# Attention: another order of the pieces whose row maxima are taken

## What was changed

The list of maxima pieces is put in another order: of row block 1, the four unmasked halves (c == 1, 384 columns) come ahead of the four masked ones (c == 0, 512 columns). They stand at positions 8 to 15. The pieces themselves, their number and the list of exponential pieces stay as they are.

```diff
         MAXES, EXPS = bank_pieces(True), bank_pieces(False)
+
+        MAXES = [p for p in MAXES if p[0] == 0] + [p for p in MAXES if p[0] == 1 and p[1] == 1] + [p for p in MAXES if p[0] == 1 and p[1] == 0] + [p for p in MAXES if p[0] > 1]
         NM, NE_ = len(MAXES), len(EXPS)
```

## What the kernel has to compute

```python
attn = jnp.einsum('bhqd,bhkd->bhqk', q, k) * scale
attn = attn + _build_alibi_bias(H, T)      # -slope * |k - q|, and -inf for k < q
attn = jax.nn.softmax(attn, axis=-1)
out = jnp.einsum('bhqk,bhkd->bhqd', attn, v)
```

## Where the time went without the edit

| what | value |
|---|---|
| median of three runs | 4118.69 us |
| the profiled execution's own time | 4122.41 us |
| its span | 4120.7 us |
| TensorE busy (PE) | 3310.0 us, 80% |
| VectorE busy (DVE) | 3544.2 us, 86% |
| ScalarE busy (ACT) | 2318.5 us, 56% |
| GpSimd busy (POOL) | 2624.8 us, 64% |

### One profiled run, no edit

How to read it: one execution, slowest core, us unless ns; L and a number is a source line. 1 busy time by engine, 2 the same in 40 slices (tenths; PEclk the granted TensorE clock), 3 DMA queues, 4 the chain that set the end, 5 groups by cost and what they waited for, 6 DMA issues and landing times. The chain is left out here.

```text
span 4120.7 us, 61159 instructions
## 1 busy us (share of the span) xinstructions
PE 3310.0 (80%) x21708; PEld 1528.5 (37%) x21708; DVE 3544.2 (86%) x5829; ACT 2318.5 (56%) x4302; POOL 2624.8 (64%) x2459
## 2 busy tenths in 40 slices
PE   5979999999994999999666877777777777776467
PEld 2633333333332555555322322322232222322166
DVE  5768888888854999999459999999999999999967
ACT  5626666666673344444356666666666666666422
POOL 1102322323231888888369999999999999998723
PEclk8979999999996999999888888888888888887689
DMA  4894555565623111111111222212222222221132
GB/s 140 283 190 63 79 80 82 81 86 73 89 32 86 35 44 45 44 47 31 30 49 58 65 64 65 61 47 68 69 65 64 65 68 60 68 56 54 42 95 85
DMA packets 274957, 299.58 MB, mean 73 GB/s; under 512 B 35583, under 2 KB 205686, under 8 KB 274646
## 3 DMA queue, kind: packets, MB, share of 16 engines
q1 hardware_dynamic: 274654, 295.68, 31.6%
HBM read 210.22 MB, written 84.51 MB: 72 GB/s over the span
## 5 line engine op out<-in xcount | busy, mean ns | idle before, releaser
L1725 POOL TENSOR_TENSOR d_dBu<-d_dtu,d_Bn 128x1024 f32<-128x1024 f32 x512 | 1219.0, 2418 | 0.1
L1560 ACT ACTIVATE d_dA<-d_dt,d_decay 128x512 f32<-128x512 f32 x1024 | 690.6, 687 | 398.7 <-DVE d_h L1808 396.6
L750 ACT ACTIVATE b_P<-b_pT 128x512 f32<-128x512 f32 (+1 forms) x1120 | 570.2, 575 | 310.6 <-PE b_pT L656 307.7
L1808 DVE TENSOR_TENSOR_SCAN d_h<-d_dA,d_last_h,d_dBu 128x512 f32<-128x512 f32 x512 | 616.8, 1262 | 15.3 <-ACT d_dA L1560 12.5
L1808 DVE TENSOR_TENSOR_SCAN d_h<-d_dA,d_dBu 128x512 f32<-128x512 f32 x512 | 585.9, 1201 | 40.3 <-ACT d_dA L1560 38.9
L783 DVE CUSTOM_DVE_ANT_0 b_pS<-b_pS,mask_qk 128x512 f32<-128x512 f32 (+1 forms) x768 | 501.6, 687 | 57.6 <-PE b_pS L666 52.5
L628 POOL TENSOR_SCALAR_AFFINE_SELECT b_P<-b_P 128x128 f32<-128x128 f32 (+2 forms) x608 | 193.8, 323 | 524.3 <-ACT b_P L750 512.7
L666 PE MATMUL b_pS<-KS,QS 99*128 99x512 bf16 (+3 forms) x1536 | 473.8, 338 | 34.4 <-PEq L85 21.6
L656 PE MATMUL b_pT<-QS,KS 118*128 118x512 bf16 (+3 forms) x1536 | 449.2, 329 | 3.1 <-ACT b_P L750 2.1
L1815 DVE TENSOR_TENSOR d_h<-d_h,d_C 128x2048 f32<-128x2048 f32 x192 | 433.6, 2258 | 0.7 <-PE d_C L1444 0.7
L1444 PE MATMUL d_C<-d_bc,d_pick 96*128 96x512 bf16 x256 | 115.1, 450 | 389.4 <-DVE d_h L1815 389.4
(11 more groups left out here) (313 smaller groups left out, 5980.4 us busy)
## 6 DMA issues: line engine op xcount, KB each, us to landing
d_Bn<-scratch_bs SPq DMA_DIRECT2D x128, 512.0 KB, 5.0
scratch_parts<-a_part SPq DMA_DIRECT2D x48, 512.0 KB, 4.1
QS<-scratch_parts SPq DMA_DIRECT2D x192, 128.0 KB, 7.3
KS<-scratch_parts SPq DMA_DIRECT2D x192, 128.0 KB, 7.9
scratch_v<-a_v SPq DMA_DIRECT2D x16, 1024.0 KB, 7.6
V<-scratch_v SPq DMA_DIRECT2D x32, 512.0 KB, 11.5
a_x<-in_L_attn_x_dram SPq DMA_DIRECT2D x16, 512.0 KB, 7.7
scratch_o<-b_O SPq DMA_DIRECT2D x16, 512.0 KB, 10.1
```

The source lines that it names most:

```text
L750: act.activation(t[:, heads[0]:heads[-1] + 1, c * CH:c * CH + w], pT[:, place % RING, 0:len(heads) * w].rearrange("p (h w) -> p h w", w=w) ...
L1560: act.activation(dA[:, m % 2, :], dt[:, c.k % 2, m, :], ACT.Exp, scale=decay[:, m, n:n + 1]).then_inc(dA_d, 1)
L1725: pool.tensor_tensor(product(c, n)[:, 2 * j:2 * j + 2, :], dtu[:, c.k % 2, 2 * j:2 * j + 2, :], Bn[:, n // BG % 2, n % BG, :].unsqueeze(1) ...
L1808: dve.tensor_tensor_scan(h[:, n % HS, m, :], dA[:, m % 2, :], product(c, n)[:, m, :], start, ALU.mult, ALU.add).then_inc(scanned, 1)
```

## On the chip

Change in run time: -0.25%.

| | before | after |
|---|---|---|
| median | 4118.79 us (8 runs) | 4107.5 us (8 runs) |
| ratio, 95% interval | | 0.9975 (0.9967 to 0.9983) |
| span of the profiled execution | 4120.7 us | 4108.2 us |
| PE, DVE busy | 3310.0, 3544.2 us | 3305.6, 3549.2 us |

The kernel is faster by 0.25%, 11.3 us between the medians, where 5.2 us were forecast. (The eight runs of before include the three told of above.) Lines stand two lower in the kernel after: L680 is L682, L773 is L775, L783 is L785, L786 is L788.

A forecast was written before the change was run, and what follows sets the result against it. At positions 8 to 15 the chain was taken to run first through VectorE, whose normalisation gates TensorE's value product. 0.33 less 0.15 is 0.18 us a unit, 5.4 us in 30 passes: 4113.5 us, range 4107 to 4119.

The forecast's parts named there:

- the normalisation, and not the load of either engine, sets the start of the value product: Attention, position 12: TensorE's first value product waits for VectorE's normalisation behind position 10, 0.94 us each pass.
- three pieces in front of it become shorter by 0.11 us each, 0.33 us together: VectorE, positions 8 to 10: masked 512-wide pieces of 0.62 us become unmasked 384-wide ones of 0.51 us, saving 0.33 us.
- some 30 passes gain: Attention: some 30 of the 34 passes have both halves of the work, so 0.18 us a unit gives 5.4 us.
- wider score products at positions 13, 14 and 15: TensorE, behind the wait: 385 against 333 ns, a cost of 0.05 us each, 0.15 us together.
- VectorE's longer pieces at positions 12 to 15 hide in its idle time: Positions 12 to 15, where TensorE leads: VectorE stood idle 0.61 us, so its 512-wide pieces are mostly hidden.
- the rival with a late VectorE at positions 16 to 18: Masked pieces leave VectorE late, the ring of three banks holds TensorE: 4136 us; slower by over 0.2% given 0.08.
- 0.94 us of wait has room for the step: TensorE before the first value product: its 0.94 us idle can take in the 0.33 us earlier start.

## Looking back

### Why the prediction was right, and too small

The main cause of the measured gain: in each pass of the attention (39 positions, at each of which TensorE computes one piece of scores and VectorE takes its row maxima) TensorE's first value product waits for VectorE's normalisation of the unit before, and three of VectorE's pieces in front of that normalisation became 384 instead of 512 columns wide. The value product started 0.52 us earlier (5.12 to 4.60 us behind the turning of the outputs), 0.16 us was given back by wider score products behind it, and 0.36 us in each of 29 passes is 10.4 us; the stage between its first and last turned maxima fell by 10.7 us and the whole kernel by 11.3 us, ratio 0.9975 (0.9967 to 0.9983).

Point by point:

- That the normalisation, and not the load of either engine, sets the start of the value product: right. With the normalisation put one piece later and the new order kept, the kernel took 4119.81 us, ratio 1.0007, and the gain was gone. With it put one piece earlier and the old order kept, the kernel took 4101.03 us, ratio 0.9961, and the stage 18.7 us less. In all six traces the value product starts 0.82 or 0.83 us behind the start of the normalisation.
- That three pieces in front of it become shorter by 0.11 us each, 0.33 us together: this term was mis-sized; it measured 0.51 us. The error is in how a row of the timeline was read. A row that folds two instructions gave 1.02 us, and half of that, 0.51 us, was taken as the time of one. But VectorE's instructions overlap in the records: the next one starts before the last one's record ends. Such a row is one start-to-start step and one whole record. One record is 0.55 us, so the step was 1.02 - 0.55 = 0.47 us, and in the changed kernel two of these pieces delay the next operation by 0.87 us, 0.44 us each. The masked pieces had been priced rightly by their starts, 0.62 us each. With the 0.47 us that the trace of before gives, the term is three times 0.15, 0.45 us, and the forecast 0.30 us a pass, 9 us in 30 passes; with 0.44 us it is three times 0.18, 0.54 us, and the forecast 0.39 us a pass, 11.7 us.
- That some 30 passes gain: one too many, since the first unit with value products has no normalisation to wait for; 29 gained.
- The Trainium skill, Perfetto Trace Analysis, section Optimizing Scalar/DVE Operations, states that the profiled latency of such an operation holds a write-acknowledgement half which overlaps with the next instruction. The trace agrees that records overlap, but not by half of a record: two narrow reductions in a row last 0.95 us in the changed kernel and the next operation starts 0.87 us behind their start, so 0.08 us of a record of about 0.54 us lies under the next one.
- That wider score products at positions 13, 14 and 15 cost 0.05 us each on TensorE, 0.15 us a pass: right, measured 0.16 us.
- That VectorE's longer pieces at positions 12 to 15 hide in its idle time, and that the rival with a late VectorE at positions 16 to 18 does not come: right. VectorE still stood idle 0.61 us ahead of position 13, and the value product behind position 18 started 0.36 us earlier than before.
- That 0.94 us of wait has room for the step: right; 0.75 us of it is left.
- The diff's pieces are both unmasked and narrow. With unmasked pieces of the full 512 columns in front of the normalisation the kernel took 4114.37 us, ratio 0.9995 (0.9985 to 1.0004), and the stage fell by 3.2 us: the width is the larger part. With only one narrow piece there it took 4113.82 us, ratio 0.999 (0.9981 to 1.0), the stage 4.4 us less.

The mechanism was right; the gain was forecast at less than half of its size. The time of 4107.5 us lies in the range of 4107 to 4119 by half a microsecond, which is less than the kernel's own spread between runs (4105.69 to 4109.97 us), so that it lies inside is luck. The chances went the wrong way: within 0.2% was given 0.68, and 0.25% was measured. With the step read from starts, 9 us or more, 0.22%, faster by over 0.2% would have been the likelier case.

### What to carry to other kernels

Price an operation in a gapless run by the distance from its start to the next one's, never by its record and never by a folded row divided by its count. Where one engine's small operation gates another engine's next stage, what counts is how much work stands in front of it: moving that operation one place forward brought 18.7 us in the stage here, reordering the pieces in front of it 10.7 us. When a reordering pays, ask first whether the gated operation itself can move. And where the effect is a few microseconds, compare the length of one pass, which repeats to 0.01 us here, before the time of the kernel.

### What the runs showed of the hardware

An unmasked 384-wide reduction out of the score bank has a record of 553 ns in the mean before the change and 534 ns after it, for the same shapes. Most of the difference is one of the four, the one that now stands right behind the reciprocal:
```profile
519.00 0.35 DVE L767 RECIPROCAL b_rden<-b_pO 128x32 f32<-128x32 f32 x1
519.27 0.50 DVE L788 TENSOR_REDUCE b_Gc<-b_pS 128x1 f32<-128x384 f32 x1
```
Its record is 0.50 us, those of the other three 0.54 to 0.55 us. A 512-wide unmasked reduction in that place has 0.63 us, at its neighbours 0.67 to 0.69 us. Why an operation right behind the reciprocal is shorter was not settled by these runs.

Two unmasked 512-wide reductions take 1.14 us from start to start where two masked ones take 1.24 us, though each masked one has a second record of 0.14 us, that of the read accumulator. So the mask and that second record together cost about 0.05 us each here, not 0.14 us; these runs do not part the two.
